# Rounding two tiles of x before the even band on ScalarE, and splitting them before the shift on GpSimd, in a fused group norm, convolution and dynamic depthwise kernel

## The chip, the cores and the metric

One Trainium2 chip, one core of it. The metric is the device time of one execution in microseconds, lower is better. The kernel before takes 1777.41 us, the median of three runs from 1776.87 to 1777.66 us.

## What is computed

The input x is 32 images of 512 channels on 56x56 pixels in float32. Cut to what matters, and with the two depthwise convolutions written once:

```python
xn = group_norm(x, groups=32)                         # mean and variance of 16 channels x 3136 pixels
f = relu(einsum('nchw,oc->nohw', xn, W_conv) + b_conv)        # 512 -> 128 channels
g = relu(xn.mean((2, 3)) @ W_conv.T + b_conv)                 # one number per image and channel
kern1 = ((g * wk + bk) * wck + bck)                    # 5x5 taps per image and channel
kern2 = ((g * wk2 + bk2) * wck2 + bck2)                # 3x3 taps, dilation 2
o1, o2 = depthwise(f, kern1), depthwise(f, kern2)
y = concat([W_fuse @ o1 + b_fuse, W_fuse @ o2 + b_fuse])      # 2 x 256 channels
out = x + y
```

## The kernel before

An image is cut into 7 groups of 8 rows (448 pixels each), and the 512 channels into 4 tiles of 128. Group number g = 7n + j is group j of image n. Five engines run their own in-order queues, tied by semaphores, and each walks the images in a loop whose body is 7 steps, one per group. In step g the queues do this.

* SyncE (`step` under `block.sync`): the DMA transpose of group g+2 (`ft<-fp`, L296), once GpSimd has finished `fp`; the store of group g-1 (L304); the load of group g+12 of x into the ring (L314), after the store of the group before has landed. All three leave one queue in this order.
* TensorE: first and second band matmuls of the depthwise step (L837 to L839, into `even_bank` and `odd_bank`), then `conv_in` of group g+2 (L782 to L784, four tiles of x with three float32 products each, since every operand is kept as a rounded part `hi` and a remainder `lo`), then `fuse` (the same lines, into `y_banks`), then the third set of band matmuls. `fuse` waits for `ol_ready`, the remainder of the odd band.
* ScalarE: rounds the even and the odd band (`round_band`, L510), rounds the four tiles of x of group g+3 (`round_x`, L486, `x_hi`), makes f of group g+2 (L495), f times gain (L500), and rounds both to half precision (`fp`, L507), for which it waits until the transpose of the group before has landed.
* GpSimd: the remainders of x of group g+3 (`split_x`, L374, `x_lo`), each behind ScalarE's rounding of its tile, then the remainder of f (`rest_of_f`, L381).
* VectorE: the remainders of the even and the odd band (L709), statistics of group g+10 (L591), for which it waits for the load, and the two additions of y and the bias to x (L719).

The weights of the convolution carry the group norm, so once per image they are made anew. The chain starts at step j = 3 and ends in step j = 4 (`NORM_FROM`), which I call the norm step. VectorE aggregates the statistics of the next image (`chan`, L660). TensorE averages them over a channel group in the last instruction of step 3 (`average_channels`, L800). VectorE copies the result and takes the deviation `dev` = `chan` - `grp` (L665, L667). ScalarE squares it (L468, between the even and the odd band), TensorE averages that (L805, behind the first tile of `conv_in`), VectorE makes `var` (L671), ScalarE takes the root (L464, between the second and the third tile of x), VectorE makes the weights `wn` in seven small operations (L677 to L684), ScalarE rounds them (`wn_hi`, L473), and GpSimd takes their remainder (`wn_lo`, L400). GpSimd also needs `dev` at the start of its norm step: `split_shift` (L389 to L395) writes the shift and the mean as two more columns of x. In the kernel before that stands ahead of all four `x_lo`, and `wn_lo` and the remainder of f stand behind them:

```python
elif j == NORM_FROM:
    split_shift(n + 1)
    split_x(g, k, at)
    rest_of_weights(n + 1)
```

`x_hi` and `x_lo` have three places for groups, so group g+3 takes the place of group g+1, whose `conv_in` ScalarE has waited for in the step before.

Of the kernel before, what the change touches and what calls it, by code (L numbers as in the profile page):

```python
# [24 lines left out]
GROUPS = H // GROUP_ROWS  # L25
# [14 lines left out]
ROUND_LEAD = 3  # L40
# [32 lines left out]
def build(nc, x, w_conv, b_conv, wk, bk, wck, bck, wk2, bk2, wck2, bck2, w_fuse, b_fuse, out):  # L73
# [3 lines left out]
    with ExitStack() as ctx:  # L77
# [266 lines left out]
        def _(pool):  # L344
# [25 lines left out]
            def split_x(g, j, at, tiles=range(CT)):  # L370
                s = small_slot(j)
                for t in tiles:
                    pool.wait_ge(xh_ready, CT * g + t + 1)
                    pool.tensor_tensor(x_lo[:, s, t, 0:CHUNK], x_ring[:, t, bass.ds(at, CHUNK)],  # L374
                                       x_hi[:, s, t, 0:CHUNK].bitcast(F32), ALU.subtract).then_inc(xl_ready, 1)
# [7 lines left out]
            def split_shift(n):  # L383

                s = small_slot(0)
                pair_hi, pair_lo = x_hi[:, s, :, CHUNK:CHUNK + 2], x_lo[:, s, :, CHUNK:CHUNK + 2]
                pool.wait_ge(dev_ready, n + 1)
                pool.sem_inc(paced, 1)
                pool.tensor_scalar(shift_pair[:, :, 0], grp[:, :, 0], -1.0, None, ALU.mult)  # L389
                pool.tensor_copy(shift_pair[:, :, 1], dev[:, :]).then_inc(pair_step, 1)  # L390
                pool.wait_ge(pair_step, 2 * n + 1)
                pool.sem_inc(paced, 1)
                pool.tensor_copy(pair_hi, shift_pair[:, :, :]).then_inc(pair_step, 1)
                pool.wait_ge(pair_step, 2 * n + 2)
                pool.tensor_tensor(pair_lo, shift_pair[:, :, :], pair_hi.bitcast(F32),  # L395
                                   ALU.subtract).then_inc(pair_ready, 1)
# [6 lines left out]
            def image(n, final):  # L403
                here, there = pool.snap(slot(n)), pool.snap(slot(n + 1))
                for j in range(GROUPS):
                    g, k, at = group_no(n, j + ROUND_LEAD), j + ROUND_LEAD, ahead(j, ROUND_LEAD, here, there)
                    if final and k >= GROUPS:
                        pass
                    elif j == NORM_FROM:
                        split_shift(n + 1)  # L410
                        split_x(g, k, at)
                        rest_of_weights(n + 1)
                    else:
                        split_x(g, k, at)
                    if not final or j + CONV_LEAD < GROUPS:
                        rest_of_f(group_no(n, j + CONV_LEAD))
# [43 lines left out]
        @block.scalar  # L460
        def _(act):
            def root(n):
                act.wait_ge(var_ready, n + 1)
                nc.scalar.activation(std, var[:, :], ACT.Sqrt).then_inc(std_ready, 1)  # L464

            def square_deviations(n):
                act.wait_ge(dev_ready, n + 1)
                nc.scalar.activation(dev2[:, :], dev[:, :], ACT.Square).then_inc(dev2_ready, 1)  # L468

            def round_weights(n):  # L470

                act.wait_ge(wn_step, n + 1)
                nc.scalar.activation(wn_hi[:, :, :], wn[:, :, :], ACT.Copy).then_inc(wnh_ready, 1)  # L473

            def image_biases(g, n):
                act.wait_ge(f_done, g + 1)
                pair = f_bank[:, CHUNK:CHUNK + 2]
                nc.scalar.activation(bias_f[:, :], pair[:, 0:1], ACT.Identity,
                                     bias=bconv_scaled[:, 0:1], scale=f_scale[:, 0:1]).then_inc(gain_ready, 1)
                nc.scalar.activation(gain[:, :], pair[:, 1:2], ACT.Relu,  # L480
                                     bias=bconv[:, 0:1]).then_inc(gain_ready, 1)
                act.wait_ge(gain_ready, 2 * n + 2)

            def round_x(j, at, tiles):
                for t in tiles:
                    nc.scalar.activation(x_hi[:, small_slot(j), t, 0:CHUNK], x_ring[:, t, bass.ds(at, CHUNK)],  # L486
                                         ACT.Copy).then_inc(xh_ready, 1)

            def make_f(g):
                act.wait_ge(f_done, g + 1)  # L490
                if not isinstance(g, int) or g > 0:
                    act.wait_ge(fl_ready, g)
                by_rows = f_bank[:, 0:CHUNK].rearrange("p (r q c) -> p q r c", q=TILES, c=TILE_COLS)
                by_tiles = f_pair[:, :, 0, :].rearrange("p q (r c) -> p q r c", c=TILE_COLS)
                nc.scalar.activation(by_tiles, by_rows, ACT.Relu,  # L495
                                     bias=bias_f[:, 0:1], scale=f_scale[:, 0:1]).then_inc(f_ready, 1)

            def make_gf(g):
                act.wait_ge(f_ready, g + 1)
                nc.scalar.activation(f_pair[:, :, 1, :], f_pair[:, :, 0, :], ACT.Copy,  # L500
                                     scale=gain[:, 0:1]).then_inc(gf_ready, 1)

            def round_f(g):
                act.wait_ge(gf_ready, g + 1)
                if not isinstance(g, int) or g > 0:
                    act.wait_ge(t_done, 16 * g)
                nc.scalar.activation(fp[:, 0, :], f_all, ACT.Copy).then_inc(fh_ready, 1)  # L507

            def round_band(b, to):
                nc.scalar.activation(o_hi[:, :, to, :], band_columns(b), ACT.Copy,  # L510
                                     scale=o_scale[:, 0:1]).then_inc(oh_ready, 1)

            def step(n, j, here, there, final=False):
                g = group_no(n, j)
                lead, rounds = g + CONV_LEAD, not (final and j + ROUND_LEAD >= GROUPS)
                convs = not (final and j + CONV_LEAD >= GROUPS)
                at = ahead(j, ROUND_LEAD, here, there)
                act.wait_ge(even_done, g + 1)
                round_band(even_bank, EVEN)
                if j == NORM_FROM and not final:  # L520
                    square_deviations(n + 1)
                act.wait_ge(odd_done, g + 1)
                round_band(odd_bank, ODD)
                if rounds:
                    if j + ROUND_LEAD >= GROUPS:
                        act.wait_ge(x_loaded[j + ROUND_LEAD - GROUPS], loads_of(n + 1))
                    round_x(j + ROUND_LEAD, at, (0, 1))
                    if j == NORM_FROM and not final:
                        root(n + 1)
                    round_x(j + ROUND_LEAD, at, (2, 3))  # L530
                if convs:
                    if j + CONV_LEAD == GROUPS:
                        image_biases(lead, n + 1)
                    make_f(lead)
                    make_gf(lead)
                    if j == NORM_FROM and not final:
                        round_weights(n + 1)
                    round_f(lead)

            def image(n, final):  # L540
                here, there = act.snap(slot(n)), act.snap(slot(n + 1))
                for j in range(GROUPS):
                    step(n, j, here, there, final)

            act.wait_ge(wnorm2_ready, 1)
            nc.scalar.activation(wnorm[:, :], wnorm2[:, :], ACT.Sqrt).then_inc(wnorm_ready, 1)
            act.wait_ge(first_loaded[0], 16)
            round_x(0, 0, range(CT))
            act.wait_ge(first_loaded[1], 16)
            round_x(1, CHUNK, range(CT))  # L550
            square_deviations(0)
            root(0)
            round_weights(0)
            image_biases(0, 0)
            make_f(0)
            make_gf(0)
            round_f(0)
            act.wait_ge(first_loaded[2], 16)
            round_x(2, 2 * CHUNK, range(CT))
            make_f(1)  # L560
            make_gf(1)
            round_f(1)
            with act.Fori(0, N - 1) as n:
                image(n, False)
            image(N - 1, True)

            act.wait_ge(even_done, CHUNKS + 1)
            act.wait_ge(y_done, y_no(CHUNKS - 1, 1))
            nc.scalar.activation(o_hi[:, :, EVEN, 0:SEAM], band_columns(even_bank)[:, :, 0:SEAM],
                                 ACT.Copy, scale=o_scale[:, 0:1]).then_inc(oh_ready, 1)  # L570
# [348 lines left out]
```

## Time and profile before

| | |
|---|---|
| median of three runs | 1777.41 us |
| the profiled execution | 1781.02 us, its span 1779.2 us |
| granted TensorE clock, mean | 0.997 |
| TensorE busy | 1700.1 us, 96% of the span |
| VectorE busy | 1363.2 us, 77% |
| ScalarE busy | 1264.4 us, 71% |
| GpSimd busy | 1428.8 us, 80% |
| busy share of the 16 DMA engines | 9 tenths or more in almost every slice |

The profile is of one execution on the core. Busy time is the union of an engine's instructions. The span runs from the first to the last instruction, and the device time is 1.8 us more. A timeline row gives the start, the time taken, the engine, the line, the operation with what it writes and reads, and, in brackets, how long the engine sat idle before it and what ended that. Rows of one kind in sequence are merged, so x4 is four instructions and the time is that of all four.

### The profile page before, as it was taken

Reading aid. Unit: us, or ns where it says so; the run is one execution under the profiler, and the core shown is the slowest. Engines: PE = TensorE matmul, PEld = TensorE weight load, DVE = VectorE, ACT = ScalarE, POOL = GpSimd, SP = SyncE. Lnnn points to the kernel's source line nnn. Section 1 sums busy time; section 2 is a strip of 40 time slices with the busy share of each in tenths; the row PEclk is TensorE's granted clock in tenths of the full one; section 3 lists DMA queues with packets and bytes.
Section 4 is the critical chain, followed back from the end, with each engine's and each line's share of the span. In section 5 each row is a group of like instructions: output and inputs, shape, how many; then the busy total and the mean of one; then the engine's idle time right before and its main releaser. Section 6 shows DMA issues by size and latency. Waiting matters only on the chain.

```text
span 1779.2 us, 56627 instructions
## 1 busy us (share of the span) xinstructions
PE 1700.1 (96%) x19630; PEld 1560.9 (88%) x19630; DVE 1363.2 (77%) x2392; ACT 1264.4 (71%) x2179; POOL 1428.8 (80%) x1325
## 2 busy tenths in 40 slices
PE   1899999999999999999999999999999999999997
PEld 1789999999999989999989999999998889999986
DVE  7678787778787777787787787787787777787754
ACT  1677777777777777777777777777777777777774
POOL 5778888888888888888888887888887888888883
PEclk9999999999999999999999999999999999999999
DMA  7599999999999999999999999999999999999966
GB/s 277 119 283 301 294 300 312 301 294 297 296 301 314 295 299 296 298 299 316 295 300 295 296 296 316 296 298 294 298 298 310 288 299 297 298 308 302 296 197 198
DMA packets 646003, 514.49 MB, mean 289 GB/s; under 512 B 416224, under 2 KB 645856, under 8 KB 645984
## 3 DMA queue, kind: packets, MB, share of 16 engines
q1 hardware_dynamic: 645984, 514.25, 98.7%
q8 instruction: 10, 0.16, 0.0%
q14 instruction: 9, 0.07, 0.0%
HBM read 205.92 MB, written 205.52 MB: 231 GB/s over the span
## 4 chain that ended last, share of the span: by engine, by line
DMA 40%; POOL 21%; ACT 10%; issue 9%; DVE 9%; SPq 5%; PE 4%; POOLq 1%; DVEq 1%; ACTq 0%
DMA ft<-fp 28%; POOL fp L381 16%; DMA x_ring<-in_x_dram 11%; ACT fp L507 7%; POOL x_lo L374 4%; DVE stats L591 4%; DVE x_ring L719 3%; ACT x_hi L486 3%; SPq L296 2%; SPq L304 2%; DVE chan L660 1%; PE y_banks L782 1%; PE f_bank L782 1%; PE y_banks L783 0%; PE y_banks L784 0%
## 5 line engine op out<-in xcount | busy, mean ns | idle before, releaser
L374 POOL TENSOR_TENSOR x_lo<-x_ring,x_hi 128x448 fp32r<-128x448 f32 x896 | 928.9, 1069 | 102.5 <-ACT x_hi L486 101.5
L591 DVE BATCH_NORM_STATS2 stats<-x_ring 128x6 f32 (+1 forms) x896 | 509.8, 615 | 285.6 <-DMA x_ring<-in_x_dram 284.5
L381 POOL TENSOR_TENSOR fp<-f_pair,fp 128x896 f16<-128x896 f32 x224 | 425.6, 1900 | 173.3 <-ACT fp L507 173.2
L719 DVE SCALAR_TENSOR_TENSOR x_ring<-y_banks,bfuse,x_ring 128x896 f32 (+3 forms) x512 | 513.2, 1018 | 52.4 <-PE y_banks L784 51.4
L486 ACT ACTIVATE x_hi<-x_ring 128x448 fp32r (+1 forms) x896 | 444.5, 568 | 0.0
L837 PE MATMUL even_bank<-band_hi,ft 128*128 128x96 f16 (+3 forms) x3136 | 389.5, 202 | 6.7 <-DMA ft<-fp 6.7
L838 PE MATMUL even_bank<-band_lo,ft 128*128 128x96 f16 (+3 forms) x3136 | 388.6, 202 | 0.0
L839 PE MATMUL even_bank<-band_hi,ft 128*128 128x96 f16 (+3 forms) x3136 | 387.5, 201 | 0.0
L507 ACT ACTIVATE fp<-f_pair 128x896 f16<-128x896 f32 x224 | 212.5, 948 | 210.4 <-DMA ft<-fp 210.4
L782 PE MATMUL f_bank<-x_hi,wn_hi 128*128 128x448 f32 (+1 forms) x896 | 349.7, 390 | 5.7 <-POOL wn_lo L400 4.4
L837 PEld LDWEIGHTS even_bank<-band_hi,ft 128*128 128x128 f16 x3136 | 298.6, 98 | 54.0 <-issue 46.6
L782 PE MATMUL y_banks<-o_hi,wfuse_hi 128*128 128x448 f32 x898 | 330.0, 367 | 5.0 <-DVE o_lo L709 3.2
L783 PE MATMUL f_bank<-x_lo,wn_hi 128*128 128x448 f32 (+1 forms) x896 | 329.6, 368 | 0.0
L784 PE MATMUL f_bank<-x_hi,wn_lo 128*128 128x448 f32 (+1 forms) x896 | 329.4, 368 | 0.0
L783 PE MATMUL y_banks<-o_lo,wfuse_hi 128*128 128x448 f32 x898 | 327.0, 364 | 0.0
L784 PE MATMUL y_banks<-o_hi,wfuse_lo 128*128 128x448 f32 x898 | 326.3, 363 | 0.0
L839 PEld LDWEIGHTS even_bank<-band_hi,ft 128*128 128x128 f16 x3136 | 299.8, 98 | 0.0
L838 PEld LDWEIGHTS even_bank<-band_lo,ft 128*128 128x128 f16 x3136 | 299.5, 98 | 0.0
L510 ACT ACTIVATE o_hi<-even_bank,o_scale 128x448 fp32r<-128x448 f32 x224 | 141.9, 634 | 179.7 <-PE even_bank L839 178.0
L839 PE MATMUL odd_bank<-band_hi,ft 128*128 128x96 f16 (+1 forms) x1568 | 212.5, 205 | 0.0
L838 PE MATMUL odd_bank<-band_lo,ft 128*128 128x96 f16 (+1 forms) x1568 | 212.5, 205 | 0.0
L837 PE MATMUL odd_bank<-band_hi,ft 128*128 128x96 f16 (+1 forms) x1568 | 212.4, 205 | 0.0
(107 smaller groups left out, 2535.5 us busy)
## 6 DMA issues: line engine op xcount, KB each, us to landing
x_ring<-in_x_dram SPq DMA_DIRECT2D x224, 896.0 KB, 6.4
out_dram<-x_ring SPq DMA_DIRECT2D x224, 896.0 KB, 5.0
ft<-fp SPq DMA_TRANSPOSE x224, 4.1
wconv_raw<-in_L_conv_W_conv_dram SPq DMA_DIRECT2D x1, 256.0 KB
wfuse_raw<-in_L_conv_W_fuse_dram SPq DMA_DIRECT2D x1, 128.0 KB
bfuse<-in_L_conv_b_fuse_dram SPq DMA_DIRECT2D x2, 0.5 KB
taps_row<-in_L_conv_wck_dram SPq DMA_DIRECT2D x2, 0.0 KB
taps_row<-in_L_conv_bck_dram SPq DMA_DIRECT2D x2, 0.0 KB
```

The lines of the kernel that those rows point to most:

```text
L374: pool.tensor_tensor(x_lo[:, s, t, 0:CHUNK], x_ring[:, t, bass.ds(at, CHUNK)], x_hi[:, s, t, 0:CHUNK].bitcast(F32), ALU.subtract).then_inc ...
L381: pool.tensor_tensor(fp[:, 1, :], f_all, fp[:, 0, :], ALU.subtract).then_inc(fl_ready, 1)
L486: nc.scalar.activation(x_hi[:, small_slot(j), t, 0:CHUNK], x_ring[:, t, bass.ds(at, CHUNK)], ACT.Copy).then_inc(xh_ready, 1)
L507: nc.scalar.activation(fp[:, 0, :], f_all, ACT.Copy).then_inc(fh_ready, 1)
L591: ins = nc.vector.bn_stats(stats[:, t, bass.ds(BN * k, BN)], x_ring[:, t, bass.ds(at, CHUNK)])
L719: ins = nc.vector.scalar_tensor_tensor(xs, y_halves[:, h, :, lo:hi], bfuse[:, h:h + 1], xs, ALU.add, ALU.add)
L782: nc.tensor.matmul(dst, w[0], m[0], start=start, stop=False)
L783: nc.tensor.matmul(dst, w[0], m[1], start=False, stop=False)
L784: return nc.tensor.matmul(dst, w[1], m[0], start=False, stop=stop)
L837: nc.tensor.matmul(dst, fh, bh, start=fresh and q == 0, stop=False, skip_group_check=True)
L838: nc.tensor.matmul(dst, fh, bl, start=False, stop=False, skip_group_check=True)
L839: ins = nc.tensor.matmul(dst, fl, bh, start=False, stop=q == TILES - 1, skip_group_check=True)
```

## The change

ScalarE rounds tiles 0 and 1 of x ahead of the even band, in every step, with the wait for the load of x ahead of them, and tiles 2 and 3 behind the odd band. In the norm step the square root now stands between tiles 2 and 3. GpSimd, in the norm step alone, takes the remainders of tiles 0 and 1 ahead of the shift, and those of tiles 2 and 3 behind it. No instruction of an arithmetic engine is added or taken away.

```diff
@@ gpsimd, image
                     elif j == NORM_FROM:
+                        split_x(g, k, at, (0, 1))
                         split_shift(n + 1)
-                        split_x(g, k, at)
+                        split_x(g, k, at, (2, 3))
                         rest_of_weights(n + 1)
@@ scalar, step
+                if rounds:
+
+                    if j + ROUND_LEAD >= GROUPS:
+                        act.wait_ge(x_loaded[j + ROUND_LEAD - GROUPS], loads_of(n + 1))
+                    round_x(j + ROUND_LEAD, at, (0, 1))
                 act.wait_ge(even_done, g + 1)
                 round_band(even_bank, EVEN)
...
                 act.wait_ge(odd_done, g + 1)
                 round_band(odd_bank, ODD)
                 if rounds:
-                    if j + ROUND_LEAD >= GROUPS:
-                        act.wait_ge(x_loaded[j + ROUND_LEAD - GROUPS], loads_of(n + 1))
-                    round_x(j + ROUND_LEAD, at, (0, 1))
+                    round_x(j + ROUND_LEAD, at, (2,))
                     if j == NORM_FROM and not final:
                         root(n + 1)
-                    round_x(j + ROUND_LEAD, at, (2, 3))
+                    round_x(j + ROUND_LEAD, at, (3,))
```

On ScalarE, the norm step in the loop's body, before, from the even band to the last tile of x:

```order
L510 ACTIVATE o_hi<-even_bank,o_scale 128x2x224
L467 REGISTER_ALU
L468 ACTIVATE dev<-dev 128x4
L510 ACTIVATE o_hi<-odd_bank,o_scale 128x2x224
L526 ISA
L486 ISA
L486 ACTIVATE x_hi<-x_ring 128x448
L486 ISA
L486 ACTIVATE x_hi<-x_ring 128x448
L464 ACTIVATE small_bank<-var 128x4
L486 ISA
L486 ACTIVATE x_hi<-x_ring 128x448
```

The same step with the change (line numbers are one higher):

```order
L487 ACTIVATE x_hi<-x_ring 128x448
L487 ISA
L487 ACTIVATE x_hi<-x_ring 128x448
L511 ACTIVATE o_hi<-even_bank,o_scale 128x2x224
L468 REGISTER_ALU
L469 ACTIVATE dev<-dev 128x4
L511 ACTIVATE o_hi<-odd_bank,o_scale 128x2x224
L487 ISA
L487 ACTIVATE x_hi<-x_ring 128x448
L465 ACTIVATE small_bank<-var 128x4
L487 ISA
L487 ACTIVATE x_hi<-x_ring 128x448
```

Two `x_hi` moved from behind both bands to ahead of the even one, and the root is behind three of them instead of two.

On GpSimd, the norm step, what differs between the two kernels, from the remainder of f of step 3 on:

```order
 L381 TENSOR_TENSOR fp<-f_pair,fp 128x896
+L373 ISA
+L374 ISA
+L374 TENSOR_TENSOR x_lo<-x_ring,x_hi 128x448
+L373 REGISTER_ALU
+L374 ISA
+L374 TENSOR_TENSOR x_lo<-x_ring,x_hi 128x448
 L387 REGISTER_ALU
 L389 TENSOR_SCALAR shift_pair<-grp 128x4
```

Two `x_lo`, each with its wait on ScalarE, now stand between the remainder of f and the first operation of the shift.

## Rows read from the trace of the kernel before

**Rows 1.** The page, engines: busy time, share of the span, instructions.
```profile
PE 1700.1 (96%) x19630; PEld 1560.9 (88%) x19630; DVE 1363.2 (77%) x2392; ACT 1264.4 (71%) x2179; POOL 1428.8 (80%) x1325
```

**Rows 2.** Waits of the whole span: total us, times, longest us.
```profile
ACT fp L507 <- DMA ft<-fp: 210.4, 192, 2.8
ACT o_hi L510 <- PE even_bank L839: 178.0, 189, 5.2
...
PEld small_bank L800 <- DVE chan L660: 51.4, 32, 24.0
...
POOL shift_pair L389 <- DVE dev L667: 38.5, 32, 1.5
```

**Rows 3.** Timeline of SyncE's queue over one image: start, time taken.
```profile
903.24 1.30 SPq L296 DMA_TRANSPOSE ft<-fp  x1
...
932.61 1.31 SPq L296 DMA_TRANSPOSE ft<-fp  x1
...
935.77 0.39 SPq L314 DMA_DIRECT2D x_ring<-in_x_dram  x1
...
947.12 1.31 SPq L296 DMA_TRANSPOSE ft<-fp  x1
...
956.81 1.53 SPq L296 DMA_TRANSPOSE ft<-fp  x1
```

**Rows 4.** A stretch: length, engines' busy us (instructions), PEclk, DMA share, GB/s.
```profile
956.00:958.00 2.00, 2.00 (x12) 1.84 (x11) 2.00 (x5) 2.00 (x5) 1.77 (x2) 1.00 0.00 1
```

**Rows 5.** Timeline of GpSimd, end of step 3 and the norm step.
```profile
945.07 1.89 POOL L381 TENSOR_TENSOR fp<-f_pair,fp 128x896 f16<-128x896 f32 x1 [0.35 <-ACT fp L507]
948.15 0.22 POOL L389 TENSOR_SCALAR shift_pair<-grp 128x4 f32<-128x4 f32 x1 [1.19 <-DVE dev L667]
...
949.41 4.15 POOL L374 TENSOR_TENSOR x_lo<-x_ring,x_hi 128x448 fp32r<-128x448 f32 x4 [0.25 <-ACT x_hi L486]
953.52 1.27 POOL L400 TENSOR_TENSOR wn_lo<-wn,wn_hi 128x512 fp32r<-128x512 f32 x1
954.76 1.89 POOL L381 TENSOR_TENSOR fp<-f_pair,fp 128x896 f16<-128x896 f32 x1
```

**Rows 6.** Timeline of ScalarE, the norm step.
```profile
946.98 0.63 ACT L510 ACTIVATE o_hi<-even_bank,o_scale 128x448 fp32r<-128x448 f32 x1 [2.08 <-PE even_bank L839]
...
948.61 1.03 ACT L486 ACTIVATE x_hi<-x_ring 128x448 fp32r x2
949.55 0.16 ACT L464 ACTIVATE small_bank<-var 128x4 f32<-128x4 f32 x1
...
951.94 0.62 ACT L473 ACTIVATE wn_hi<-wn 128x512 fp32r<-128x512 f32 x1
952.47 0.93 ACT L507 ACTIVATE fp<-f_pair 128x896 f16<-128x896 f32 x1
```

**Rows 7.** Timeline of VectorE, step 3 and the norm step.
```profile
942.43 2.21 DVE L591 BATCH_NORM_STATS2 stats<-x_ring 128x6 f32 x4 [1.79 <-DMA x_ring<-in_x_dram]
...
947.79 0.16 DVE L667 TENSOR_TENSOR dev<-chan,grp 128x4 f32<-128x4 f32 x1
...
951.08 0.69 DVE L684 TENSOR_TENSOR wn<-wconv_t,small_bank 128x512 f32<-128x512 f32 x1
```

**Rows 8.** Timeline of the setup: three VectorE operations, and GpSimd beside them.
```profile
12.41 0.16 DVE L613 TENSOR_TENSOR babs<-babs,bconv 128x1 f32<-128x1 f32 x1
...
14.34 0.93 DVE L622 TENSOR_TENSOR tap_abs<-tap_abs,tap_coef 128x68 f32<-128x68 f32 x1
...
16.73 0.51 DVE L631 TENSOR_TENSOR bconv_scaled<-bconv,f_scale 128x1 f32<-128x1 f32 x1
...
13.12 4.09 POOL L374 TENSOR_TENSOR x_lo<-x_ring,x_hi 128x448 fp32r<-128x448 f32 x4 [9.17 <-ACT x_hi L486]
```

**Rows 9.** Timelines of ScalarE, VectorE and TensorE's weight loads, step j = 0.
```profile
915.61 0.62 ACT L510 ACTIVATE o_hi<-even_bank,o_scale 128x448 fp32r<-128x448 f32 x1
...
918.08 0.67 DVE L709 SCALAR_TENSOR_TENSOR o_lo<-odd_bank,o_scale,o_hi 128x448 fp32r<-128x448 f32 x1
...
918.87 0.19 PEld L782 LDWEIGHTS y_banks<-o_hi,wfuse_hi 128*128 128x128 f32 x1 [0.35 <-issue]
```

## The prediction

> **What bounds the kernel now.** I read the busy shares first, then the waits, then one image in the middle of the span on every queue. TensorE is busy 96% [rows 1], so a gain can only come out of its few waits. One returns in every image. The average over channels (L800) waits for VectorE's statistics: 51.4 us over 32 times, of which the first, in the setup, is 24.0, so 27.4 / 31 = 0.88 us per image [rows 2]. A smaller one shows at the first step of an image, 0.35 us ahead of the fuse, which starts 0.12 us after the odd remainder ends at 918.75 [rows 9]. Together they are about 1.23 us of a period of 53.57 us (from the transpose at 903.24 to that at 956.81, [rows 3]). This is the most that any reordering elsewhere can give back: 31 x 1.23 = 38 us.
>
> Why are the statistics late? Follow the wait back. They start at 942.43, when the load of x issued at 935.77 lands. That load is third in SyncE's queue, 3.16 us behind the transpose at 932.61 [rows 3, 7]. A transpose leaves when GpSimd has finished `fp`. ScalarE's `fp` waits for the transpose before it 192 times out of 224 [rows 2], that is in every step but the norm step. So the transposes form a chain of their own: from 903.24 to 932.61 there are four gaps of 7.34 us on average, two more of 7.26 lead to 947.12, and then comes one of 9.69 us, to 956.81 [rows 3]. The DMA engines have nothing to do from 956 to 958 [rows 4]. The long gap is the norm step, and the whole image hangs on this loop: transpose at 932.61, load, statistics, L800, `dev` at 947.79, the weights, `fp`, transpose at 956.81 (24.20 us), and four ordinary gaps (29.37 us). TensorE's wait at L800 is where this loop shows.
>
> In the norm step GpSimd sets the end. Its `fp` of step 3 ends at 946.96. It waits 1.19 us for `dev`, spends until 949.41 on the shift and a wait for ScalarE, then 4.15 us on four `x_lo`, then `wn_lo` at 953.52, then `fp` at 954.76 [rows 5]. `wn_hi` had been ready at 951.94 + 0.62 = 952.56 [rows 6].
>
> **The change, part by part.**
>
> *GpSimd, two `x_lo` ahead of the shift.* They cost 2 x 4.15 / 4 = 2.08 us either way. Now they fill the 1.19 us that GpSimd waited, and they need `x_hi` 0 and 1, which ScalarE can now make in its own wait of 2.08 us ahead of the even band (1.03 us of work, [rows 6]). GpSimd alone would run through: `x_lo` to 946.96 + 0.04 + 2.08 = 949.08, shift about 1.1 to 950.2, `x_lo` to 952.3. That is 1.2 us sooner than 953.52. What is late next is `wn_hi`: ended at 952.56, plus the 0.17 us that GpSimd took to start behind ScalarE's previous `fp` (944.90 to 945.07, the start in [rows 5]), gives 952.73. `wn_hi` hardly moves, since its input `wn` ends at 951.77 [rows 7], at most 0.1 us. Gain of this term: 953.52 - 952.73 = 0.79 us, at most 0.89. The `fp` behind it starts at 953.97, after ScalarE's `fp` (to 953.40), so nothing else holds it.
>
> *ScalarE's other moves in the norm step.* The root at 949.55 waits for `var`, not for the tile ahead of it, and has one tile less work between the odd band and itself in sum: nothing. Behind it one tile less leaves 0.5 us, but `f_pair` needs TensorE: nothing.
>
> *ScalarE in the other six steps.* Two tiles of x are 1.03 us ahead of the even band. The idle time there is 178.0 / 224 = 0.79 us on average [rows 2] and none at j = 0 [rows 9], so the bands get up to 1.03 us later. Where that matters is `fuse`, behind VectorE's odd remainder. At j = 0 ScalarE would do the even band at 915.61 + 1.03 = 916.64 and end the odd one near 917.9, before VectorE takes the odd remainder at 918.08. So the cover is VectorE's own lateness, 0.2 us thick here; without it each 0.1 us would be a TensorE wait. The transposes and the loads also move earlier against TensorE by the gain, and this widens it. I take nothing.
>
> *A cost that the diff does not show.* `dev` (two inputs in SBUF, 0.16 us) now runs while GpSimd runs `x_lo`. Before, GpSimd stood still there. The setup shows what this does: an operation with two such inputs takes 0.16 us while GpSimd is idle, but 0.93 and 0.51 us beside four `x_lo`, which ran 13.12 to 17.21, some 1.02 each. They end at 15.27 and 17.24, just behind the end of the second (15.17) and of the fourth [rows 8]. So VectorE waits for the running `x_lo` and is let in at its end. In the norm step `dev` starts 0.83 us behind the end of `fp`; the first `x_lo` would end 0.04 + 1.04 = 1.08 behind it, and `dev` 0.03 to 0.10 later, at 948.07 to 948.14 instead of 947.95. The mean wait for `dev` is 38.5 / 32 = 1.20 us [rows 2], as here (1.19), so this image is typical. I take 0.12 us. It goes down the whole chain (square, L805, `var`, `wn`), and TensorE will wait some 0.1 us at L805. The page "SBUF — State Buffer" of the Trainium skill, section "Who interferes with whom", has this as a rule: a VectorE instruction with two SBUF inputs contends with a GpSimd instruction that reads SBUF, and whichever issues first holds the port for its whole instruction. By it the term is the same 0.12; were there no such rule, the sum would be the 0.79 alone.
>
> *The sum.* 0.79 - 0.12 = 0.67 us per image, below the 1.23 us that TensorE can give. There are 31 norm steps, and the last acts on no later L800: 30 x 0.67 = 20 us. The profiled execution took 1781.0 us (span 1779.2), so 1761.0; it stands 3.6 us above the median of 1777.4, which gives **1757.4 us**. The bounds of the known terms: no collision and `wn_hi` 0.1 us earlier, 30 x 0.89 = 27 us, 1750.7; half of the gain lost to later bands, 1767.
>
> **The rivals.**
>
> *Slower: `dev` misses the first `x_lo`.* For it: `dev` starts 1.20 - 0.36 = 0.84 us behind `fp` on average (0.36 us lie between its start and GpSimd's at 948.15), and to 1.08 there is only 0.24 us. If the load lands some tenths later against the transposes, `dev` comes when the second `x_lo` has begun, and ends at 0.04 + 2.08 + 0.03 = 2.15 us instead of 1.00 behind `fp`: 1.15 us late. Against a gain of 0.79 this loses 0.36 us per image, 30 x 0.36 = 11 us: 1788. It decides once two thirds of the images miss. Against it: load and `fp` both follow the same chain of transposes, so their distance should stay. Chance 0.11.
>
> *No change: the bands eat it.* If ScalarE's later bands hold `fuse` by 0.5 to 0.8 us in one or two steps per image, TensorE loses what L800 gives back. For it: ScalarE has no idle time at j = 0. Against it: the 0.2 us of cover, and 0.67 us more of it as the loads come earlier. Chance 0.07 for within 3.6 us of 1777.4, and 0.12 for a part of it (1763 to 1773).
>
> *No collision.* `dev` gets through, or falls ahead of the first `x_lo`: 30 x 0.79 = 24 us, 1753.7. Against it speak the three rows of the setup. Chance 0.15.
>
> *More than that.* If a gap between transposes shrinks too, TensorE's 1.23 us is the limit: 38 us, 1740. The even gaps of 7.3 us, with the DMA engines full outside the hole, speak against it. Chance 0.05.
>
> **How the numbers follow.** The forecast holds 0.50 (1754 to 1763). Faster by over 0.2% (3.6 us, about what a measurement of this kernel can tell from no change) are forecast, part, no collision and more: 0.82. Same 0.07, slower 0.11. The range leaves out the slower case and the largest gain and takes in the bounds: 1749 to 1773 us.
>
> **What would show it.** Right: the long gap between transposes falls from 9.69 to about 9.0 and the others stay near 7.3; `wn_lo` starts right behind `wn_hi`; GpSimd no longer waits for `dev`; `dev` takes 0.3 us or so instead of 0.16; TensorE's wait at L800 falls from 0.88 by half or more and a small one appears at L805. Wrong: `dev` at 1.2 us or more (the first rival); new waits of TensorE ahead of `y_banks` for the odd remainder (the second); `dev` still at 0.16 beside a running `x_lo` (the third); a long gap that did not shrink, which would mean that GpSimd did not set the end of the norm step.

## The result

The changed kernel takes 1762.33 us (median of four, 1761.91 to 1762.94) against 1777.14 us of the kernel before on the same chips. The ratio is 0.9917, with a 95% interval of 0.9900 to 0.9934. The forecast was 1757.4 us, with a range of 1749 to 1773. Between the two profiled executions 19.1 us went (1781.02 to 1761.91), between the medians 14.8.

### The profile page after: what moved, and what is told of

Same layout as the page of the kernel before. It is cut to its first block, busy times and chain, and to the rows that moved or that the text cites. A ratio compares the mean times of both kernels' runs of the same rounds, so it can differ in the third digit from the quotient of the medians.

```text
span 1760.2 us, 56627 instructions
## 1 busy us (share of the span) xinstructions
PE 1701.0 (97%) x19630; PEld 1563.4 (89%) x19630; DVE 1381.1 (78%) x2392; ACT 1265.8 (72%) x2179; POOL 1419.3 (81%) x1325
## 4 chain that ended last, share of the span: by engine, by line
PE 59%; DMA 17%; POOL 7%; ACT 5%; DVE 5%; SPq 3%; issue 3%; POOLq 0%; DVEq 0%; ACTq 0%
DMA ft<-fp 11%; PE f_bank L786 7%; POOL fp L381 7%; PE f_bank L788 7%; PE f_bank L787 7%; PE y_banks L786 6%; DMA x_ring<-in_x_dram 6%; PE y_banks L787 6%; PE y_banks L788 6%; PE even_bank L841 4%; PE even_bank L842 4%; PE even_bank L843 4%; ACT fp L508 3%; DVE stats L595 2%; PE odd_bank L841 2%
## 5 line engine op out<-in xcount | busy, mean ns | idle before, releaser
L487 ACT ACTIVATE x_hi<-x_ring 128x448 fp32r (+1 forms) x896 | 465.5, 566 | 0.0
L496 ACT ACTIVATE f_pair<-f_bank,bias_f,f_scale 128x448 f32<-128x448 f32 x224 | 162.5, 726 | 169.5 <-PE f_bank L788 168.3
```

## The profile after

Lines of ScalarE are one higher than before, lines of VectorE and TensorE four higher: L667 is now L671, L800 is L804, L805 is L809. The page of the kernel after, engines, and the chain that ended last:

```profile
PE 1701.0 (97%) x19630; PEld 1563.4 (89%) x19630; DVE 1381.1 (78%) x2392; ACT 1265.8 (72%) x2179; POOL 1419.3 (81%) x1325
...
PE 59%; DMA 17%; POOL 7%; ACT 5%; DVE 5%; SPq 3%; issue 3%; POOLq 0%; DVEq 0%; ACTq 0%
```

The same line of the kernel before:

```profile
DMA 40%; POOL 21%; ACT 10%; issue 9%; DVE 9%; SPq 5%; PE 4%; POOLq 1%; DVEq 1%; ACTq 0%
```

TensorE has the same work in both. The chain of the kernel before ran through transposes, loads and GpSimd, and that of the kernel after runs mostly through TensorE. The waits of the kernel after (engine, line, what for: us in total, times, longest):

```profile
ACT f_pair L496 <- PE f_bank L788: 168.3, 191, 2.1
...
ACT fp L508 <- DMA ft<-fp: 73.8, 136, 2.8
...
PEld small_bank L804 <- DVE chan L664: 29.4, 14, 24.0
...
POOL wn_lo L400 <- ACT wn_hi L474: 25.4, 32, 2.3
...
PEld small_bank L809 <- ACT dev L469: 11.6, 30, 0.9
...
PE small_bank L809 <- ACT dev L469: 1.2, 2, 0.7
POOL shift_pair L389 <- DVE dev L671: 1.2, 2, 1.0
```

Against [rows 2]: the wait for the averages at L804 fell from 27.4 us beside the first one to 5.4. GpSimd no longer waits for `dev`, but for `wn_hi`. ScalarE's `fp` waits for a transpose 136 times, not 192. So the loop of the transposes is no longer closed in every step, and TensorE sets the pace in part. The row of `f_pair` shows less: in e3 below `f_pair` waits as long for TensorE (161.8 us), and `fp` still waits for a transpose 190 times.

A wait at L809 is new. Its two rows differ: 11.6 us on the weight loads, 1.2 us on the matmuls, since the matmul ahead still runs while the next weight load waits. One norm step, a matmul and the weight load behind it:

```profile
939.46 0.36 PE L788 MATMUL f_bank<-x_hi,wn_lo 128*128 128x448 f32 x1
```
```profile
939.77 0.30 PEld L809 LDWEIGHTS small_bank<-dev,group_avg 128*128 128x128 f32 x2 [0.33 <-ACT dev L469]
```

The weight load waited 0.33 us and starts at 939.77, while the row of the matmul ahead lasts until 939.82.

SyncE's queue of the kernel after, transposes from step 3 on:

```profile
931.29 1.53 SPq L296 DMA_TRANSPOSE ft<-fp  x1
...
938.52 1.30 SPq L296 DMA_TRANSPOSE ft<-fp  x1
...
947.47 1.53 SPq L296 DMA_TRANSPOSE ft<-fp  x1
...
954.93 1.30 SPq L296 DMA_TRANSPOSE ft<-fp  x1
```

The long gap fell from 9.69 us [rows 3] to 8.95, and the one behind it is 7.46. The norm step on VectorE and GpSimd, the timelines of the kernel after:

```profile
939.14 0.34 DVE L671 TENSOR_TENSOR dev<-chan,grp 128x4 f32<-128x4 f32 x1
```
```profile
936.47 1.89 POOL L381 TENSOR_TENSOR fp<-f_pair,fp 128x896 f16<-128x896 f32 x1 [1.24 <-ACT fp L508]
938.32 2.08 POOL L374 TENSOR_TENSOR x_lo<-x_ring,x_hi 128x448 fp32r<-128x448 f32 x2
940.37 0.22 POOL L389 TENSOR_SCALAR shift_pair<-grp 128x4 f32<-128x4 f32 x1
...
941.35 2.09 POOL L374 TENSOR_TENSOR x_lo<-x_ring,x_hi 128x448 fp32r<-128x448 f32 x2
944.17 1.28 POOL L400 TENSOR_TENSOR wn_lo<-wn,wn_hi 128x512 fp32r<-128x512 f32 x1 [0.73 <-ACT wn_hi L474]
```

The two `x_lo` ahead of the shift, one by one:

```profile
938.32 1.15 POOL L374 TENSOR_TENSOR x_lo<-x_ring,x_hi 128x448 fp32r<-128x448 f32 x1
```
```profile
939.42 0.98 POOL L374 TENSOR_TENSOR x_lo<-x_ring,x_hi 128x448 fp32r<-128x448 f32 x1
```

The first ends at 939.47. `dev` was issued at 939.14 beside it and ends at 939.48, 0.01 us behind that end. GpSimd is done at 943.44 and waits 0.73 us for ScalarE's `wn_hi`.

The period of an image, from the 18th to the 214th transpose, 196 gaps or 28 images. First the kernel after, (1664.68 - 182.92) / 28 = 52.92 us:

```profile
182.92 1.31 SPq L296 DMA_TRANSPOSE ft<-fp  x1
...
1664.68 1.30 SPq L296 DMA_TRANSPOSE ft<-fp  x1
```

The kernel before gives 53.57 us in the same count, but this execution was itself 3.6 us above the median of 1777.41. The second experiment below is the kernel before with an edit that changes nothing. Its profiled execution (1777.16 us) is near its median, and it has (1680.01 - 184.31) / 28 = 53.42 us:

```profile
184.31 1.31 SPq L296 DMA_TRANSPOSE ft<-fp  x1
...
1680.01 1.31 SPq L296 DMA_TRANSPOSE ft<-fp  x1
```

30 x (53.42 - 52.92) = 15.0 us, which is the 14.8 of the medians.

## The experiments

Ten kernels, each in five rounds beside the kernel before. "dev" is the median time of that operation in us (of 32, the first one in the setup), "late" TensorE's wait (weight loads) for the square of `dev`, the whole span, of which the setup has 0.8 us.

| kernel | median us | ratio to before (95%) | dev | late |
|---|---|---|---|---|
| after | 1762.33 | 0.9917 (0.9900 to 0.9934) | 0.36 | 11.6 |
| e1, `dev` from PSUM | 1755.69 | 0.9884 (0.9869 to 0.9899) | 0.16 | 0.8 |
| e2, before, `dev` from PSUM | 1776.94 | 1.0000 (0.9991 to 1.0009) | 0.16 | 0.8 |
| e3, ScalarE's half | 1769.90 | 0.9963 (0.9949 to 0.9976) | 0.16 | 0.8 |
| e4, GpSimd's half | 1807.63 | 1.0173 (1.0159 to 1.0187) | 0.16 | 0.8 |
| e5, norm step alone | 1767.66 | 0.9944 (0.9931 to 0.9958) | 0.62 | 17.9 |
| e6, four ahead | 1762.30 | 0.9919 (0.9905 to 0.9933) | 0.39 | 11.3 |
| e7, `dev` later | 1790.76 | 1.0075 (1.0062 to 1.0089) | 0.78 | 39.2 |
| e8, later, from PSUM | 1771.78 | 0.9967 (0.9955 to 0.9980) | 0.16 | 21.4 |
| e9, norm step, PSUM | 1755.72 | 0.9874 (0.9859 to 0.9889) | 0.16 | 0.8 |
| e10, steps 3 and 4 | 1762.42 | 0.9913 (0.9900 to 0.9927) | 0.38 | 10.8 |

### Is the new wait the collision of `dev` with `x_lo`?

`dev` reads `chan` and `grp`, both in SBUF. The means also lie in PSUM, where `grp` was copied from:

```diff
-nc.vector.tensor_tensor(dev[:, :], chan[:, :, 0], grp[:, :, 0], ALU.subtract)
+means = small_bank[:, 0:2 * CT].rearrange("p (t s) -> p t s", s=2)[:, :, 0]
+nc.vector.tensor_tensor(dev[:, :], chan[:, :, 0], means, ALU.subtract)
```

> The changed kernel, but dev takes its second input from PSUM and so has one input in SBUF. Theory (dev waits for the running x_lo because both read SBUF twice, and this costs TensorE 0.37 us per image at L809): dev falls from 0.36 to 0.16 us, the wait at L809 vanishes, the loop of the transposes then needs about 53.57 - 0.9 = 52.7 us, so the time falls by 6 to 11 us from 1762.3, to about 1754. Rival (dev is late for another reason, such as the busy PSUM or GpSimd taking the semaphore late): dev stays at 0.36 us and the time at 1762.

1755.69 us, 6.6 less than the kernel after, at the lower end of the 6 to 11 expected. The tile's rows of VectorE, and the waits of TensorE's weight loads for the square:

```profile
L672 DVE TENSOR_TENSOR dev<-chan,small_bank x32: 157/158/159, 35.2 to 1673.9; 128x4 f32<-128x4 f32 x32
```
```profile
PEld small_bank L810 <- ACT dev L469: 0.8, 1, 0.8
```

Minimum, median and longest are 0.16 us, and no wait at L810 is left outside the setup. In the kernel after the same operation took:

```profile
L671 DVE TENSOR_TENSOR dev<-chan,grp x32: 161/364/923, 35.4 to 1680.4; 128x4 f32<-128x4 f32 x32
```

The kernel before with this edit alone:

> The kernel before with the same edit of dev alone. Theory: GpSimd stands still while dev runs there, so nothing changes, 1777 within 2 us. Rival (reading PSUM makes the chain itself shorter): 3 us or more faster than before.

1776.94 against 1776.51 us: no difference. So the edit gains nothing by itself, only where GpSimd is at work beside `dev`.

### Which half carries the gain?

ScalarE's half alone (GpSimd's lines as before):

```diff
-                        split_x(g, k, at, (0, 1))
                         split_shift(n + 1)
-                        split_x(g, k, at, (2, 3))
+                        split_x(g, k, at)
```

> ScalarE's half of the change alone: GpSimd keeps the shift ahead of all four x_lo. Theory (GpSimd sets the end of the norm step, and only its own order gives the gain): x_lo starts right behind the shift instead of 0.25 us later, 30 x 0.25 = 7.5 us at most, 1770 to 1777; dev stays at 0.16 us. Rival (the gain comes from ScalarE's earlier tiles): 1762.

1769.90 us, 6.6 less than before, near the most that was expected. GpSimd, the norm step of this kernel:

```profile
943.54 0.22 POOL L389 TENSOR_SCALAR shift_pair<-grp 128x4 f32<-128x4 f32 x1 [1.06 <-DVE dev L670]
...
944.35 0.21 POOL L395 TENSOR_TENSOR x_lo<-shift_pair,x_hi 128x8 fp32r<-128x8 f32 x1
944.59 4.15 POOL L374 TENSOR_TENSOR x_lo<-x_ring,x_hi 128x448 fp32r<-128x448 f32 x4
```

From the start of the shift to `x_lo` it is 1.05 us, against 1.26 in [rows 5].

GpSimd's half alone (ScalarE's lines as before):

> GpSimd's half alone: ScalarE rounds x behind both bands as before. Theory: the first x_lo still starts at 949.41, the shift goes behind two of them, and wn_lo starts 1.2 us later than before, so 30 x 1.2 = 36 us slower, about 1813. Rival (the place of the shift alone gives the gain): 1762 to 1777.

1807.63 us, 31 slower, where 36 was expected. GpSimd, the norm step:

```profile
910.13 2.10 POOL L374 TENSOR_TENSOR x_lo<-x_ring,x_hi 128x448 fp32r<-128x448 f32 x2 [2.43 <-ACT x_hi L487]
912.20 0.23 POOL L389 TENSOR_SCALAR shift_pair<-grp 128x4 f32<-128x4 f32 x1
```

It waits 2.43 us for tiles that ScalarE rounds only behind its bands, and the shift, which was ready, stands behind them. The two halves do not add: the first is worth 6.6 us, the second costs 31 alone, and together they give 14.8.

### Does GpSimd still set the end of the norm step?

```diff
-                        split_x(g, k, at, (0, 1))
+                        split_x(g, k, at)
                         split_shift(n + 1)
-                        split_x(g, k, at, (2, 3))
```

> The changed kernel, but GpSimd takes all four x_lo ahead of the shift. Theory (behind the change wn_hi of ScalarE sets the end of the norm step, and GpSimd has 0.73 us of wait ahead of wn_lo): GpSimd then waits for x_hi 2 and 3 and ends the shift about when wn_hi is ready, so 1762 within 3 us. Rival (GpSimd still sets the end): slower by 10 us or more.

1762.30 us, the same. GpSimd then waits 9.4 us in all for `wn_hi` instead of 25.4, so this order used up most of its reserve, and the time didn't move. It does not set the end any more.

### What if `dev` comes later?

Both kernels get an operation whose result nothing reads:

```diff
                 if norms and j == NORM_FROM:
+                    nc.vector.bn_stats(wsq[:, 0:BN], wconv_raw[:, 0:CHUNK])
                     norm_deviations(n + 1)
```

> The changed kernel with one idle operation of 0.6 us on VectorE (statistics of 448 elements of the raw weights, into a scratch tile) ahead of the copy of the means. dev then starts about 1.25 us behind the end of GpSimd's fp, in the second x_lo. Theory (dev waits for the end of whichever x_lo runs): dev ends at 2.15 us behind fp instead of 1.09, takes about 0.9 us, TensorE waits some 1.0 us more at L809, and the time is 25 to 32 us above the changed kernel, near 1790: the first rival of the prediction, made on purpose. Rival (dev is late by a fixed amount): 0.5 us later, 1775.

> The same idle operation in the kernel whose dev reads its means from PSUM. Theory: dev stays at 0.16 us and is later by the 0.55 us of the operation alone, so 5 to 16 us above that kernel, 1761 to 1772. Rival (GpSimd delays it here too): as late as with both inputs in SBUF, 1785 or more.

1790.76 and 1771.78 us. On the changed kernel the operation costs 28.4 us, on the one with `dev` from PSUM 16.1, at the upper end of what was expected. One norm step of e7, VectorE and GpSimd:

```profile
952.50 0.62 DVE L735 BATCH_NORM_STATS2 wsq<-wconv_raw 128x6 f32<-128x448 f32 x1
953.03 0.15 DVE L669 COPY grp<-small_bank 128x8 f32<-128x8 f32 x1
953.22 0.75 DVE L671 TENSOR_TENSOR dev<-chan,grp 128x4 f32<-128x4 f32 x1
```
```profile
951.86 2.08 POOL L374 TENSOR_TENSOR x_lo<-x_ring,x_hi 128x448 fp32r<-128x448 f32 x2
954.16 0.22 POOL L389 TENSOR_SCALAR shift_pair<-grp 128x4 f32<-128x4 f32 x1 [0.22 <-DVE dev L671]
```

The first of the two `x_lo`, by itself:

```profile
951.86 1.15 POOL L374 TENSOR_TENSOR x_lo<-x_ring,x_hi 128x448 fp32r<-128x448 f32 x1
```

It ends at 953.01. `dev` is issued at 953.22 and ends at 953.97, just behind the end of the second at 953.94. A fixed delay would not do this: `dev` took 0.34 us in the changed kernel when it came 0.33 us ahead of the end of an `x_lo`, and 0.75 here, 0.72 ahead. This is the mechanism of the slower rival of the prediction: it needs `dev` only half a microsecond later.

### Are the moves in the other six steps worth anything?

```diff
-                if rounds:
-
-                    if j + ROUND_LEAD >= GROUPS:
-                        act.wait_ge(x_loaded[j + ROUND_LEAD - GROUPS], loads_of(n + 1))
+                early = rounds and j == NORM_FROM
+                if early:
+                    act.wait_ge(x_loaded[j + ROUND_LEAD - GROUPS], loads_of(n + 1))
                     round_x(j + ROUND_LEAD, at, (0, 1))
...
                 if rounds:
+                    if not early:
+                        if j + ROUND_LEAD >= GROUPS:
+                            act.wait_ge(x_loaded[j + ROUND_LEAD - GROUPS], loads_of(n + 1))
+                        round_x(j + ROUND_LEAD, at, (0, 1))
                     round_x(j + ROUND_LEAD, at, (2,))
```

> The changed kernel, but ScalarE moves tiles 0 and 1 ahead of the even band in the norm step alone. Theory (the moves in the other six steps lie beside idle time and are worth nothing): 1762 within 2 us, and GpSimd waits for x_hi in the other steps as before. Rival (the later bands of the other steps cost part of the forecast gain): 1757 to 1760.

Both were wrong. 1767.66 us: without those moves the change loses 5.3 of its 14.8 us. `dev` takes 0.62 us in the median. GpSimd's `fp` in steps 2 and 3 and that of the norm step:

```profile
932.21 1.89 POOL L381 TENSOR_TENSOR fp<-f_pair,fp 128x896 f16<-128x896 f32 x1
939.69 1.92 POOL L381 TENSOR_TENSOR fp<-f_pair,fp 128x896 f16<-128x896 f32 x1
948.63 1.89 POOL L381 TENSOR_TENSOR fp<-f_pair,fp 128x896 f16<-128x896 f32 x1
```

No idle time stands behind them, where the kernel before had 0.35 us at step 3 [rows 5] and the kernel after has 1.24. GpSimd starts its four `x_lo` late, behind ScalarE's tiles, and is then full to the end of the step. Its `fp` of step 3 ends later, at 941.61, with it the first `x_lo`, and so `dev`:

```profile
942.20 0.52 DVE L674 TENSOR_TENSOR dev<-chan,grp 128x4 f32<-128x4 f32 x1
```

`dev` is issued 0.59 us behind the end of `fp` here, and 0.78 in the kernel after. So more of the first `x_lo` is still ahead of it. Two kernels test this path, the same edit with `dev` from PSUM, and the moves kept in step 3 as well (`early = rounds and j in (NORM_FROM - 1, NORM_FROM)`).

> ScalarE moves tiles in the norm step alone, and dev reads its means from PSUM. With both inputs of dev in SBUF, leaving the other six steps alone had cost 5.3 us: at step 3 GpSimd then has no idle time, its fp ends later, so does the first x_lo, and dev waits longer (0.62 instead of 0.36 us). Theory (the six steps' moves are worth something only through that wait of dev): with dev free of it, no difference remains, 1755.7 within 2 us. Rival (the late fp costs time by itself, through the transposes): about 1761.

> The changed kernel, but ScalarE moves tiles 0 and 1 ahead of the even band in steps 3 and 4 alone. Theory (of the six other steps only the one ahead of the norm step matters, since its fp is what the first x_lo and so dev stand behind): 1762.3 within 1.5 us, dev at 0.36 us. Rival (the gain builds up over all the steps): between 1763 and 1767.

1755.72 and 1762.42 us. Free of the collision, the six steps are worth nothing. With it, step 3 alone is worth all of the 5.3 us.

## Why the prediction was right or wrong

* *What bounded the kernel, and what the change moves*: right. The loop of transpose, load, statistics, weights and transpose was the bound. GpSimd set the end of the norm step, the long gap fell from 9.69 to 8.95 us where about 9.0 was forecast, and `wn_hi` is what GpSimd waits for now. e6 shows that GpSimd's order behind the first two tiles no longer matters, and e3 and e4 that neither half does this alone.
* *The collision of `dev`*: right in kind, too small in size. 0.12 us was taken, the lower end of what its own rows gave (0.12 to 0.19); it is 0.36 - 0.16 = 0.20 in the median, and the period of the kernel after is 52.92 - 52.70 = 0.22 us above that of e1. Where `dev` ends was forecast well: 1.11 to 1.18 us behind the end of `fp`, and it is 1.12 in the image shown. But `dev` is issued nearer to `fp` than the forecast took from the kernel before, 0.78 us behind its end and not 0.83 in the images shown (in the mean of 31 norm steps 0.78 and 0.85), and that much less of distance is as much more wait. e1 and e7 show that it is the running `x_lo`. The page "SBUF — State Buffer" of the Trainium skill, section "Who interferes with whom", states that a VectorE instruction with at most one SBUF input, outside the two-port modes, does not contend with GpSimd. e1 agrees: there `dev` with one SBUF input took 0.16 us, beside a running `x_lo` in all 31 norm steps. Without the collision the change would have given 1755.7; the rival had said 1753.7.
* *Nothing in the other six steps*: wrong. The cover that the forecast looked at, `fuse` on TensorE, held: TensorE's small waits ahead of the fuse fell from 6.6 us in all to 0.4. But it looked only for a cost. The gain is in GpSimd, which had 0.35 us to spare at step 3 (1.24 with the early tiles), and it comes through the collision alone: e9, without it, shows none.
* *TensorE can give 1.23 us per image*: wrong, and it capped the rival of a larger gain too high. Two readings went into it. The 0.35 us ahead of the fuse is one image's; over the whole span it is 6.6 us in 23 waits, 0.21 per image. And the idle time of weight loads was counted as lost time, but the matmul ahead runs on beside it. The matmuls of the kernel before waited (46.8 - 23.6) / 31 = 0.75 us per image for the statistics, and ahead of the fuse its matmuls have three waits of 3.2 us in all:

```profile
PE small_bank L800 <- DVE chan L660: 46.8, 32, 23.6
...
PEld y_banks L782 <- issue: 6.6, 23, 0.7
...
PE y_banks L782 <- DVE o_lo L709: 3.2, 3, 1.4
```

In e1 only 5.0 us of the wait at the averages is left outside the setup, and the period is (1658.25 - 182.79) / 28 = 52.70 us against 53.42 of e2. So about 0.7 us per image was to be had, and 0.5 of it was taken.

```profile
182.79 1.31 SPq L296 DMA_TRANSPOSE ft<-fp  x1
...
1658.25 1.30 SPq L296 DMA_TRANSPOSE ft<-fp  x1
```

* *The other gaps stay*: one did not. The gap behind the norm step went from 7.24 us in the mean of 28 images to 7.44. ScalarE's `fp` behind the norm step waited 0.80 us for the transpose in the kernel before. In the kernel after it does not: the work ahead of it has waited for TensorE, and that sets its start. First the kernel before, then the kernel after:

```profile
960.91 0.95 ACT L507 ACTIVATE fp<-f_pair 128x896 f16<-128x896 f32 x1 [0.80 <-DMA ft<-fp]
```
```profile
949.67 0.35 ACT L479 ACTIVATE bias_f<-f_bank,bconv_scaled,f_scale 128x1 f32<-128x1 f32 x1 [0.96 <-PE f_bank L788]
...
951.75 0.95 ACT L508 ACTIVATE fp<-f_pair 128x896 f16<-128x896 f32 x1
```

So 0.2 us of the 0.74 was given back at once, because TensorE's own pace was near.

* *The sum*: too large. 0.67 us per image was forecast (20 us), and 53.42 - 52.92 = 0.50 came (15 us). The terms that failed are two. The collision was put at 0.12 and is 0.22. The 0.79 of GpSimd came to 0.72: that is what e1 gains against e2 without the collision, 53.42 - 52.70. The 0.79 itself was read rightly, since `wn_lo` starts 0.90 us behind the end of `wn_hi` in the mean of e2 and 0.08 in the kernel after; what was left out is the growth of the other gaps. In e1 the long gap is 0.94 us shorter than in e2 (8.74 against 9.68, means of 28 images), and the other six together are 0.22 longer.
* *From the profiled execution to the median*: the step was right, and a near match beside it is chance. The gain was put on the median of the kernel before, 1777.4 - 20 = 1757.4, and 1762.3 was measured. The sum of 1761.0 for a profiled execution looks better beside the 1761.9 measured, but only because the one profiled execution stood 3.6 us above its median and the other 0.4 below. The extra of the first, 0.15 us per image against e2, is spread over its gaps, with 0.03 on the long one (9.71 against 9.68), and its `wn_lo` starts 0.89 us behind `wn_hi`, as in e2. So it did not spoil the terms of the sum. Whether the kernel after also hides such disturbances, because TensorE and not the loop of the transposes sets the pace, is left open; its runs spread over 1.0 us and those of the kernel before over up to 6, but on different numbers of runs.

## What to carry to other kernels

When an operation is moved into another engine's idle time, list what runs on the other engines in that time, since the idle engine may have been the reason that they were fast. Here a subtraction of four elements per partition cost 6.6 us of 1762, and reading one operand from PSUM gave it back. And where two engines pass tiles on, move both ends or neither: the consumer moved alone was 31 us slower. Compare a forecast gain with the difference of the medians, here 20 against 14.8: the profiled executions differ by 19.1, and 4 us of that is the distance of the two from their medians. And when a long gap of a loop shrinks, ask of each other gap what would hold it next.

The best version is e1 (or e9), the change with `dev` from PSUM: 1755.69 us, ratio 0.9884 (0.9869 to 0.9899) to the kernel before.

## What the runs showed of the hardware

A VectorE operation on 128x4 elements with both inputs in SBUF takes 0.16 us beside an idle GpSimd and up to 0.92 beside a running subtraction of 1.0 to 1.15 us. It is let in at the end of that instruction even when GpSimd has the next one queued behind it: in all 31 norm steps of the kernel after `dev` ends 0.01 to 0.07 us behind the end of the `x_lo` in which it was issued. Idle time of the weight loads is not lost one for one: in the kernel after they waited 11.6 us at L809 (0.8 of it in the setup) and the matmuls 1.2, and e1, where all of it outside the setup is gone, is 6.6 us faster.
